# Matches copied by VectorE, counted a group later, and one identity sum of each tile on GpSimd

### What does this kernel compute?

```python
norm = feat / jnp.maximum(jnp.linalg.norm(feat, axis=-1, keepdims=True), 1e-12)
A = jnp.einsum('bnc,cc,bcm->bnm', norm, W, jnp.swapaxes(norm, 1, 2))
A = A.reshape(b, n, t, nd)
top_A = jnp.argmax(A, axis=-1)                       # best match in each of the t rows
top_feat = local_feat[arange(b)[:, None, None], arange(t)[None, None, :], top_A]
x = jnp.swapaxes(top_feat.reshape(b * n, t, c), 1, 2)
y = lax.conv_general_dilated(x, conv_w, window_strides=(1,), padding='VALID', ..., feature_group_count=c) + conv_b
ln = (y - mu) * lax.rsqrt(var + LN_EPS) * ln_gamma + ln_beta
act = jnp.where(ln >= 0, ln, NEG_SLOPE * ln)
out = jnp.mean(act, axis=1)
```

### What does the change do?

For tiles 2 to 7, VectorE in place of ScalarE copies the transposed matches to `eq_t`, behind the z of the same group. The stage `count` of these tiles stands one group later on all engines. Of each tile's pairs, only the one numbered 5 (before: 3 and 7) is summed on TensorE by the identity, and the others on GpSimd; the last three pairs of all stay on TensorE.

```diff
-NEAR_STAGES = {"sim0": 0, "sim1": 1, "turn": 3, "count": 4}
+NEAR_STAGES = {"sim0": 0, "sim1": 1, "turn": 3, "count": 5}
...
-PE_SUMS = [3, 7]
+PE_SUMS = [5]
...
@@ VectorE, near(tile, stage)
+                elif stage == "turn" and tile >= 2:
+                    dve.wait_ge(S["et_ready"], tile + 1)
+                    V.tensor_copy(eq_t[:].rearrange("p t n -> p (t n)"), ps[:, NEAR_BANK, :].bitcast(F16)).then_inc(S["et_copied"], 1)
                 elif stage == "count":
...
@@ ScalarE, near(tile, stage)
-                if stage == "turn":
+                if stage == "turn" and tile < 2:
                     act.wait_ge(S["et_ready"], tile + 1)
                     A(eq_t[:].rearrange("p t n -> p (t n)"), ps[:, NEAR_BANK, :].bitcast(F16), ACT.Copy).then_inc(S["et_copied"], 1)
```

### What does the profiler show before the change?

One profiled execution on the slowest core, in us unless ns is written; L12 is line 12 of the kernel. 1 busy time (PEld: TensorE's weight loads), 2 busy tenths in 40 slices (PEclk: granted clock), 3 DMA queues, 4 the chain that ended last, 5 costly groups with the idle time before them and its releaser, 6 DMA issues.

```text
span 346.8 us, 7289 instructions; the slowest of 8 cores (345.7 to 346.8 us)
## 1 busy us (share of the span) xinstructions
PE 314.8 (91%) x2578; PEld 181.3 (52%) x2578; DVE 271.9 (78%) x628; ACT 263.2 (76%) x777; POOL 243.5 (70%) x266
## 2 busy tenths in 40 slices
PE   4998899999999989799999989998999999997864
PEld 3794566666666648694333434444444444353333
DVE  2687896978779655849999789797989888988774
ACT  1247796868668664068644699999999999999992
POOL 6351896658545475949999127878887878787985
PEclk9999999999999999789999999999999999999998
DMA  5451040522304012020000000001000010000000
GB/s 135 140 113 43 4 47 3 89 47 44 58 1 61 3 32 62 0 60 31 2 1 23 0 11 15 16 20 28 15 2 23 16 26 15 24 17 24 15 2 31
DMA packets 9577, 11.25 MB, mean 32 GB/s; under 512 B 1594, under 2 KB 7748, under 8 KB 9540
## 3 DMA queue, kind: packets, MB, share of 16 engines
q1 hardware_dynamic: 8448, 10.17, 13.5%
q10 hardware_dynamic: 1092, 0.61, 0.7%
HBM read 3.69 MB, written 1.06 MB: 14 GB/s over the span
## 4 chain that ended last, share of the span: by engine, by line
PE 46%; ACT 26%; DVE 18%; DMA 4%; issue 3%; POOL 2%; SPq 1%; DVEq 0%
ACT junk L1372 13%; ACT z_ring L1384 8%; PE ps L805 6%; PE ps L490 4%; PE ps L682 4%; PE ps L492 4%; PE ps L491 4%; DVE z_ring L1185 3%; PE ps L618 2%; PE ps L666 2%; PE ps L638 2%; PE ps L801 2%; DMA x_pix<-in_x 2%; PE ps L652 2%; DVE mx L999 2%
## 5 line engine op out<-in xcount | busy, mean ns | idle before, releaser
L1532 POOL TENSOR_TENSOR acc<-z_ring,acc 128x512 f32<-128x512 f32 x69 | 87.9, 1275 | 23.0 <-ACT z_ring L1384 16.6
L1185 DVE SCALAR_TENSOR_TENSOR z_ring<-ps,ssq,rows_bc 128x256 f32<-128x256 f32 x208 | 86.3, 478 | 1.8
L1372 ACT ACTIVATE junk<-ps 128x256 f16<-128x256 f32 x208 | 80.9, 462 | 1.0 <-PE ps L863 0.7
L1384 ACT ACTIVATE z_ring<-z_ring 128x1024 f32<-128x1024 f32 x51 | 58.6, 1155 | 0.0
L1372 ACT ACTIVATION_READ_ACCUMULATOR junk<-ps 128x1 f32 x208 | 57.1, 287 | 0.0
L1465 POOL TENSOR_TENSOR big<-big,rz 128x512 f32<-128x512 f32 (+1 forms) x25 | 25.7, 1026 | 33.0 <-DVE rz L1014 32.6
L860 PE MATMUL ps<-big,ot 128*128 128x512 f16 x104 | 39.5, 380 | 7.1 <-DVE z_ring L1185 7.1
L861 PE MATMUL ps<-big,ot 128*128 128x512 f16 x104 | 39.4, 379 | 0.0
L1268 ACT ACTIVATE big<-ps 64x512 f32<-64x512 f32 x49 | 28.8, 587 | 3.4 <-PE ps L652 3.1
L1522 POOL TENSOR_TENSOR z_ring<-w_taps,feat 128x512 f32<-128x512 f32 x20 | 27.1, 1377 | 5.1 <-ACT feat L1311 5.1
L999 DVE TENSOR_REDUCE mx<-ps 128x8 f32<-128x512 f32 (+1 forms) x25 | 16.8, 671 | 15.7 <-PE ps L618 15.7
(11 more groups left out here) (207 smaller groups left out, 795.5 us busy)
## 6 DMA issues: line engine op xcount, KB each, us to landing
z_ring<-z_ring SPq DMA_DIRECT2D x6, 256.0 KB, 4.1
ot_mix<-ot SPq DMA_DIRECT2D x16, 96.0 KB, 2.1
out<-out_sb SPq DMA_DIRECT2D x8, 128.0 KB, 2.1
feat<-in_w_qkv SPq DMA_DIRECT2D x1, 768.0 KB, 8.7
res_even<-z_ring SPq DMA_DIRECT2D x3, 256.0 KB, 4.0
w_taps<-taps_apart SPq DMA_DIRECT2D x12, 64.0 KB, 3.3
res_odd<-z_ring SPq DMA_DIRECT2D x3, 256.0 KB, 3.9
x_pix<-in_x SPq DMA_DIRECT2D x4, 128.0 KB, 5.4
```

The lines of the kernel that those rows point to most:

```text
L1185: last = V.scalar_tensor_tensor(z_ring[:, slot, u, at], ps[:, pair_bank(2 * p + u), at], ssq[:, slot, 2, n:n + 1], rows_bc[:, 0, :], ALU.m ...
L1372: last = A(junk[:, g % 4 * 2 + o, :], ps[:, pair_bank(g), o * C:(o + 1) * C], ACT.Square, accum_out=ssq[:, g // 2 % ZR, 0, n:n + 1])
L1384: A(z, z, ACT.Prelu, alpha=NEG_SLOPE).then_inc(S["l_ready"], 1)
L1532: G.tensor_tensor(acc[:, u, :], *terms, ALU.add).then_inc(S["l_added"], 1)
```

### What were the times without the change?

| | before |
|---|---|
| median of three runs | 348.24 us (348.14 to 348.81) |
| profiled execution, its own time | 348.62 us |
| its span, slowest core (all: 345.7 to 346.8) | 346.8 us |
| busy in the span: PE / DVE / ACT / POOL | 314.8 / 271.9 / 263.2 / 243.5 us |
| busy in 210 to 310 us: PE / DVE / ACT / POOL | 94.5 / 86.2 / 99.1 / 81.1 us |
| one addition on POOL, 128x512 f32 (L1532) | 1275 ns, 69 times |
| VectorE's idle time before L1178 for ScalarE's L1393, 205 to 325 us | 14.5 us, 18 times |
| chain that ended last: PE / ACT / DVE | 46 / 26 / 18% |

### What did the forecast say?

The prediction took ScalarE to bound the last stage, where all of the change acts. Its terms, -6.2 + 6.9 + 1.0 = +1.7 us, gave 349.9 us, with a range of 344.5 to 353.0.

### Faster or slower?

Change in run time: +2.4%.

| | before | after |
|---|---|---|
| median | 348.34 us (348.14 to 348.81, 6 runs) | 356.57 us (354.16 to 359.27, 6 runs) |
| ratio, with its 95% interval | | 1.0238 (1.0177 to 1.0298) |
| spans of the eight cores, profiled execution | 345.7 to 346.8 us | 350.8 to 357.2 us |
| additions on POOL, 128x512 f32, into `acc` from `z_ring` and `acc` | 69 | 77 |
| first to last square root of ScalarE, core 7 | 139.6 us | 142.6 us |

What follows compares the result with a forecast made beforehand.

Steps and rivals of the forecast that it cites:

- ScalarE bounds the stage, and six copies of 1.03 us come off it: -6.2 us.: Last stage: ScalarE, busy over 99%, sets the pace; taking six copies of turned matches off it saves 6.2 us.
- Three stalls of 2.3 us: +6.9 us.: Last stage: the later count delays the next similarity; ScalarE wants y at 4.9 us, gets it at 7.2, three times.
- VectorE's copy of some 1.1 us.: Last stage: VectorE gains one copy of some 1.1 us per tile, rising to about 97% of a 17 us tile.
- 1 us in all for results late by VectorE's copy.: Last stage: 1 us allowed in total for results that come late because VectorE also copies.
- I expect nothing from these two: Per tile, four f32 matmuls (about 0.9 us) off TensorE and one 1.28 us sum onto GpSimd: no effect on time.
- the 17% of the prediction: GpSimd's claimed free share of the last stage, given as room for one more sum of 1.28 us per tile.
- The strongest way to the other side: Last stage: y banks filled ahead let ScalarE make up most of each stall; ends at 344.5 us; faster had chance 0.33.
- My 349.9: The forecast time in us of the whole changed kernel, with chance 0.55 for slower.
- the first two terms: Last stage: 6.2 us saved by ScalarE's six removed copies, and 6.9 us lost in its three stalls.
- the allowance: Last stage: the 1.0 us added for results late by VectorE's copy.

### Why the prediction had the direction and missed the size

The main cause of the outcome is the distance of one group between the count of a tile and the first similarity of the next. With the count a group later, TensorE stands 2.9 us in front of the similarity of tiles 3, 5 and 7 until VectorE has written half of the one-hot matrix, ScalarE runs out of work, and three of its beats (from one of its square roots to the next, one group of pairs) are 5.2 us in place of 2.56. With that similarity alone moved one group later the changed kernel took 348.80 us in place of 356.57, and with the late count alone the kernel before took 360.87 us in place of 348.57. The prediction had this mechanism. What it lacked were the price of the sum moved to GpSimd (2.3 us) and that of TensorE's clock (2.8 us).

Point by point:

- *ScalarE bounds the stage, and six copies of 1.03 us come off it: -6.2 us.* Right in kind. A beat with the copy was 3.47 us against 2.56 without, so a copy cost 0.91 us and the six cost 5.5, not 6.2.
- *Three stalls of 2.3 us: +6.9 us.* Right in place, number and cause, and too small in size. ScalarE waited 2.35 us for the first pair, but the second pair came late too, and a beat grew by 2.7: +8.1 us. That the 2.35 us came out was partly luck. The prediction let ScalarE want the pair 4.9 us after the start of the count and get it at 7.2; at the second stall of core 7 it was 5.4 and 7.7 us, and the two errors cancelled. A core whose clock did not fall measures both terms together with the small ones: 142.6 us from first to last square root, against 139.6.
- *VectorE's copy of some 1.1 us.* It took 0.68. I had costed it at one element a cycle; its 1024 f16 elements from PSUM took as long as the 512 f32 elements of half a one-hot operation, 0.68 us each. The Trainium skill, VectorE: DVE Perf Modes, "Why PSUM operands drop a tier", has it that a PSUM operand limits VectorE to its two-elements mode, and to one element with f32. The two durations agree with that, though they are of different operations.
- *1 us in all for results late by VectorE's copy.* Of the six beats that lost the copy, two came down to 2.90 us and not to 2.56, which is 0.7 us. The copy is not what held them: on core 7 the squares in them followed TensorE's pairs, these stood behind transposes that had waited for VectorE's `eq` (0.20 us by the matmuls), and the copy began only 0.64 us before the beat ended. So the term was near in size and wrong in cause.
- *"I expect nothing from these two"*, of the sum moved from TensorE to GpSimd. This step failed. Half of it held: with this part alone the beats stayed as they were, so TensorE's relief was worth nothing. But GpSimd, with 19% free by the average from 210 to 310 us (81.1 us busy; the 17% of the prediction was a misreading), had fallen behind, and at the end of the kernel there is nothing left to hide that: it folds the last tile's sum 6.0 us after ScalarE's last square root where it did so 3.6 us after, and the last addition on VectorE waits for it. The tail, from the last square root to the end, went from 9.3 to 11.6 us, +2.3 us. With this part alone the kernel took 350.04 us against 348.32, and without it the changed kernel took 352.76.
- *TensorE's clock* had no term in the sum, and this was the second step that failed. TensorE idles in the three waits, and after some of them, on some cores, it came back at 1.2 GHz (granted clock 0.50 in 4 us of core 6, matmuls 0.43 us apart in place of 0.21). A beat was then 6.8 to 8.1 us and not 5.2. The time is that of the slowest of eight cores, so one core with falls is enough. With small matmuls of unused results in the wait no long beat grew past 5.3 us, and the kernel took 353.73 us: the falls are worth 2.8 us by the medians. The Trainium skill, TensorE: Matmul & The Clock Gate, "What's actually happening", says that a gate passes half or all of the pulses of TensorE's clock by how busy it has been; the two distances between matmuls agree with that.
- *The strongest way to the other side*, that filled y banks would let ScalarE make up most of a stall, did not come: a beat behind a stall was 3.02 us and the next ones 2.56, as behind the same similarities before the change, and nothing was made up. Its 344.5 us was also 0.4 too high by its own terms: two thirds of 6.2 us off 348.2 leave 344.1.

By the measured terms the sum is 348.3 - 5.5 + 8.1 + 0.7 + 2.3 = 353.9 us, and the changed kernel without the falls took 353.73. The 2.8 us of the clock are the difference from there to 356.57, so they test nothing by themselves. My 349.9 was short by 2.3 us for the tail, 2.8 for the clock and 1.9 in the first two terms, and 0.3 too long in the allowance.

Neither place of the count is good with the copy on VectorE while the similarities stay. Put back a group earlier it made TensorE wait for the copy, 8.5 us in six waits, and the kernel took 357.84 us. A group later it is right for the copy and wrong for the next similarity. With that similarity moved too, at 348.80 us, the change gains nothing: from first to last square root it takes 138.2 us, only 1.4 less than before, since three beats now hold both similarities and take 4.0 us, and the tail of 11.0 us, 1.7 longer, uses that up. The same with two identity sums a tile on TensorE was not run.

### What carries over to other kernels?

When a stage of a software pipeline moves later, count the way from it to the next stage that needs its result, in beats of the engine that bounds. Where the spacing is uneven (six groups, then seven), the short one decides. An average share of free time does not say that an engine keeps up at the end: count what it still has in hand when the last input is made. And a new wait on TensorE can cost twice, once as a stall and once as a clock that comes back halved, and the slowest core sets the time.

### What did the runs show of the hardware?

The same program with the same waits (2.93 us at the longest of the matmuls' waits, on cores 4, 6 and 7 alike) had no fall of the clock on core 7, one on core 4 and three on core 6 in one execution, and so spans of 350.8, 352.9 and 357.2 us. I had expected cores with like programs to behave alike. A shorter wait was enough, too: with the count of the changed kernel back at its old place, TensorE stood for 2.01 to 2.03 us before the count of tile 2 on all eight cores, and then the granted clock fell to 0.50 on cores 0, 1, 3, 4 and 6 and not on 2, 5 and 7. What makes one core's clock fall at a wait and another's not was not tried.
